# Dividing VectorE's steps into parts at the waits for its own results, and a new order of the parts

### Which function is being tuned?

```python
x = ln(x + attn16(x))                       # A: softmax attention, 16 heads of 16
x = ln(x + xattn16(x, ctx))                 # B: 77 keys
x = ln(x + bitlinear_mlp(x))                #    activations quantized to 8 bits, ternary weights, silu gate
x = ln(x + rotary_attn16(x))                # C: the same attention with rotary q and k
D = pairwise_euclidean(ctx, x)              # 77 x 256, per batch entry
R[i, j] = D[i, j] + min(R[i-1, j], R[i, j-1], R[i-1, j-1])     # time warping
x = ln(x + expand(ctx, backtrack(R)))       # each ctx row is added to the columns of its stretch of the path
x = ln(x + routed_attn16(x))                # D: normalized q and k, 15 routed heads (3 chosen) and shared ones
```

### What does the change do?

Each VectorE step has a list of its signals; a "|" in the list now divides the step into parts. The order of VectorE has one mark for each part, and a step is a generator that gives the turn back at each division; the wait stands at the start of the next part. Steps of one part are as before: the two score reductions of "max" and "max2" among them. Two waits at the end of a step (of "hq" and "down") move into the next step of the chain that needs them. The orders of all five engines are new; VectorE's grows from about 830 to about 1,430 marks.

```diff
 def line_of(phases, engine, nb):
-    left = [iter([(phase, step) for step in chain(phase, b) if takes_part(step, engine)]) for phase, b in chains_of(phases, nb)]
+    left = [iter([(phase, step, i) for step in chain(phase, b) if takes_part(step, engine)
+                  for i in range(len(parts(step, engine)))]) for phase, b in chains_of(phases, nb)]
...
+def parts(step, engine):
+
+    out = [[]]
+    for x in told(step, engine):
+        if x == "|":
+            out.append([])
+        else:
+            out[-1].append(x)
+    return out
...
-            "rot": ["dve_step", "k_rotated"] if att == "A3" else ["norms2"],
+            "rot": ["dve_step", "|", "k_rotated"] if att == "A3" else ["norms2"],
             "max": ["max_done"] * 2, "max2": ["max_done"] * 2, "shift": ["q_shifted"],
...
+            "norm": ["dve_step", "|", "normed"] + ["|", "x_used"] * (att == "A1" and step[-1] == 1),
...
+            "down": ["down_taken"], "ln": ["dve_step", "|"] * 2 + ["var_ready"],
+            "fq": ["dve_step", "|"] * 3 + ["scales_ready", "|", "dve_step", "|", "xq_ready"],
+            "gu": ["gated", "|", "hid_ready"], "hq": ["dve_step", "|"] * 3 + ["scale_ready"], "dist": ["dist_ready"],
+            "start": ["dve_step", "|", "warp_started"],
+            "row": ["dve_step", "|"] * (step[-1] > 0 and step[-1] % PART == 0) + ["low_ready", "|", "row_ready"],
+            "choice": ["dve_step", "compared"], "code": ["dve_step", "|", "codes_ready"],
+            "cross": ["dve_step", "|"] * 6 + ["ends_met"],
+            "back": ["found_ready", "|", "turn_ready"], "turns": ["rear_turned"], "columns": ["dve_step", "|", "columns_made", "|", "columns_placed"],
+            "gate": ["logits_taken", "|", "logits_ready"], "mix": ["dve_step", "|"] * 5 + ["mixed"],
...
+                def hold(self, ins, name):
+
+                    n = self.seen.get(name, 0)
+                    self.tell(ins, name, self.step)
+                    yield
+                    self.wait(name, self.step, nth=n)
...
+            def walk_parts(eng, engine, do):
+                reached, going = {}, {}
+                for phase, step, part in lines[engine]:
+                    if part == 0:
+                        ck = Clock(eng, reached)
+                        ck.move(phase, step)
+                        going[phase, step[2]] = do[phase](ck, step)
+                    ended = next(going[phase, step[2]], "ended") == "ended"
...
-                            ck.link(dve.tensor_tensor(low, above(t)[:, 0:W], above(t)[:, 1:W + 1], ALU.min), "low_ready")
+                            yield from ck.hold(dve.tensor_tensor(low, above(t)[:, 0:W], above(t)[:, 1:W + 1], ALU.min), "low_ready")
...
-                            link(ck, dve.reciprocal(rc[s][:, t, :].unsqueeze(2), o[:, :, HD:HD + 1]))
+                            yield from hold(ck, dve.reciprocal(rc[s][:, t, :].unsqueeze(2), o[:, :, HD:HD + 1]))
```

Of VectorE's order, a stretch of pass B and one of the warping, before and after:

```diff
-            "6aaab6aab7abb77baacbbaaadccbbaaabbcabaadcbbbcaabbcebddecceeccbbcfdddfcccccddceddefdeccgdddfeedddfefegfgeddffhgeeeggffhhg"
+            "baaaadcbbbbbbbbcaaaabbbbcebbbbddecccceccccbbebcccccbdfcddfccccccccccccddddcccceeddddfddddddeccccgdddfdddddeeeeddddddddfe"
...
-            "nlnnkmmllmmllooomolmmmmnnmnnppppoYYoYnYYYYYYYYYYYYmYYYnYYnmYnnYYYYYnYpYYYYYYpYYYYmYnYYYoYYoYmYYoYYnYYYYoYYYoYYnYnooYoYYp"
+            "YYYYYYYYYmYYYoYYmYYYnYYYYYYYoYnYmYYoYYYmYYYYYYYYnYnYYYYoYYYYYYYYYYYnoonYYoYYnYYoYYYYYYYYYYYYYYYYYYYYYYYYnYYYYYYpYYYYYYYY"
```

More of the change, by code:

```diff
@@ L350, in signals, with told @@
 def signals(step, engine):
+    return [x for x in told(step, engine) if x != "|"]
+def parts(step, engine):
[6 more added lines that the diff above has]
+    return out
+def told(step, engine):
     kind, att = step[0], step[1]
@@ L369, in signals @@
[L369 to L372, removed]
@@ L373, in signals @@
-            "cross": ["dve_step"] * 6 + ["ends_met"],
-            "back": ["found_ready", "turn_ready"], "turns": ["rear_turned"], "columns": ["dve_step", "columns_made", "columns_placed"],
-            "gate": ["logits_taken", "logits_ready"], "mix": ["dve_step"] * 5 + ["mixed"],
+            "norm": ["dve_step", "|", "normed"] + ["|", "x_used"] * (att == "A1" and step[-1] == 1),
+            "sum": ["summed"], "mean": ["mean_taken", "|", "dve_step", "|", "scale_found"],
+            "round": ["dve_step", "|"] * 2 + ["weights_rounded"],
@@ L428, in __init__ @@
         for engine, line in lines.items():
-            for _, step in line:
-                seen = {}
-                for x in signals(step, engine):
+            told_before = {}
+            for _, step, part in line:
+                seen = told_before.setdefault(step, {})
+                for x in parts(step, engine)[part]:
                     self.total[x] += 1
@@ L435, in __init__ @@
         in_bank, cores, uses = [None] * BANKS, [], 0
-        for _, step in lines["pe"]:
+        for _, step, _ in lines["pe"]:
             for use in bank_uses(step):
@@ L693, in segment, with __init__ @@
             class Clock:
-                def __init__(self, eng):
-                    self.eng, self.step, self.seen, self.s, self.turn, self.reached = eng, None, {}, None, None, {}
+                def __init__(self, eng, reached):
+                    self.eng, self.step, self.seen, self.s, self.turn, self.reached = eng, None, {}, None, None, reached
                 def move(self, phase, step):
@@ L763, in walk @@
             def walk(eng, engine, do):
-                ck = Clock(eng)
-                for phase, step in lines[engine]:
+                ck = Clock(eng, {})
+                for phase, step, _ in lines[engine]:
                     ck.move(phase, step)
                     do[phase](ck, step)
+            def walk_parts(eng, engine, do):
[6 more added lines that the diff above has]
+                    ended = next(going[phase, step[2]], "ended") == "ended"
+                    assert ended == (part == len(parts(step, engine)) - 1), step
             def alone(eng):
@@ L897, in do @@
                                     dve.wait_ge(sems["turn_ready"], ck.at("turn_ready", ("back", "W", g - 1, 0)))
-                            ck.link(dve.memset(cost[:, 0, 0:LAG + 1, :], BIG), "dve_step")
+                            yield from ck.hold(dve.memset(cost[:, 0, 0:LAG + 1, :], BIG), "dve_step")
                             ck.tell(dve.tensor_copy(cost[0:32, 0, 0:2, 0:1], edge[:, 0:2].unsqueeze(2)), "warp_started", step)
-                            if ck.due("warp_started", step):
-                                dve.wait_ge(sems["warp_started"], ck.at("warp_started", step))
                         elif kind == "row":
@@ L959, in do @@
                                 ins = dve.tensor_copy(turn[32 * q:32 * q + 32, BACK:BACK + 1], turn[0:32, BACK:BACK + 1])
-                            ck.link(ins, "dve_step")
+                            yield from ck.hold(ins, "dve_step")
                             ck.tell(dve.tensor_copy(found[0:96, :, W:W + 1],
@@ L1033, in do @@
                             ck.wait_bank_full(step)
-                            ck.link(dve.tensor_scalar(scale, ck.bank(step)[:, 0:1], 1.0 / (HID * D), EPS, ALU.mult, ALU.max),
+                            yield from ck.hold(dve.tensor_scalar(scale, ck.bank(step)[:, 0:1], 1.0 / (HID * D), EPS, ALU.mult, ALU.max),
                                     "mean_taken")
-                            ck.link(dve.reciprocal(inverse, scale), "dve_step")
+                            yield from ck.hold(dve.reciprocal(inverse, scale), "dve_step")
                             ck.tell(dve.reciprocal(wq_inv[:, i:i + 1], inverse), "scale_found", step)
@@ L1045, in do @@
                                     dve.tensor_scalar(wq_up[:], wq_inv[:, 1:2], 1.0 / QMAX, None, ALU.mult)
-                            ck.link(dve.tensor_scalar(part, part, inverse, MAGIC, ALU.mult, ALU.add), "dve_step")
-                            ck.link(dve.tensor_scalar(part, part, MAGIC, 1.0, ALU.subtract, ALU.min), "dve_step")
+                            yield from ck.hold(dve.tensor_scalar(part, part, inverse, MAGIC, ALU.mult, ALU.add), "dve_step")
+                            yield from ck.hold(dve.tensor_scalar(part, part, MAGIC, 1.0, ALU.subtract, ALU.min), "dve_step")
                             ck.tell(dve.tensor_scalar(flat[i][:, j * cols:(j + 1) * cols], part, -1.0, None, ALU.max),
@@ L1647, in vector_steps, with hold @@
                 def vector_steps(dve):
-                    def link(ck, ins):
-                        ck.link(ins, "dve_step")
+                    def hold(ck, ins):
+                        yield from ck.hold(ins, "dve_step")
                     def do(ck, step):
@@ L1664, in do @@
                                 dve.wait_ge(sems["q_tokens"], ck.at("q_tokens", ("k", att, b)))
-                            rotate(dve, qr[s][:, 1], qk[s][:, 1], r3[s][:], lambda ins: link(ck, ins),
```

(26 more changed lines are left out.)

96 lines of the change are left out of this document (55 added, 41 removed).

### Where does the old version spend its time?

One profiled execution on the slowest core, in us unless ns is written; L12 is line 12 of the kernel. 1 busy time (PEld: TensorE's weight loads), 2 busy tenths in 40 slices (PEclk: granted clock), 3 DMA queues, 4 the chain that ended last, 5 costly groups with the idle time before them and its releaser, 6 DMA issues.

```text
span 1015.5 us, 18308 instructions; the slowest of 8 cores (1002.7 to 1015.5 us)
## 1 busy us (share of the span) xinstructions
PE 807.2 (79%) x6870; PEld 487.2 (48%) x6870; DVE 772.5 (76%) x1975; ACT 596.3 (59%) x1350; POOL 228.2 (22%) x265
## 2 busy tenths in 40 slices
PE   0799999999788997788899866556868763899985
PEld 0555465555455554464466533223645331565553
DVE  4579777567867888798666888997588998867674
ACT  1454575676856667627464666466447667456653
POOL 1000011122100221282132320100270710285302
PEclk9889899999999898799999987786968775999998
DMA  3823000211100000210010000000200000100001
GB/s 55 192 86 115 2 22 1 82 34 52 39 1 2 1 33 1 85 43 10 20 47 23 10 28 6 4 27 21 81 7 6 2 13 1 38 25 25 2 1 42
DMA packets 24592, 32.57 MB, mean 32 GB/s; under 512 B 7974, under 2 KB 12830, under 8 KB 24120
## 3 DMA queue, kind: packets, MB, share of 16 engines
q1 hardware_dynamic: 24504, 31.40, 11.0%
HBM read 22.35 MB, written 9.05 MB: 31 GB/s over the span
## 4 chain that ended last, share of the span: by engine, by line
PE 49%; DVE 23%; ACT 20%; issue 3%; POOL 0%; DMA 0%; DVEq 0%; POOLq 0%; ACTq 0%
PE pj L1229 9%; PE pj L1262 9%; ACT pr L1501 9%; PE pj L1292 8%; DVE mp L1694 7%; PE pj L1218 6%; PE pj L1369 3%; PE pj L1270 2%; PE pj L1239 2%; DVE found L980 2%; DVE cost L921 2%; PE pj L1344 2%; DVE turn L989 2%; PE pj L1405 2%; PE pj L1356 1%
## 5 line engine op out<-in xcount | busy, mean ns | idle before, releaser
L1694 DVE TENSOR_REDUCE mp<-pj 128x2 f32<-128x512 f32 (+1 forms) x448 | 265.4, 652 | 38.0 <-PE pj L1344 35.3
L1501 ACT ACTIVATE pr<-pj 128x512 f32<-128x512 f32 (+1 forms) x448 | 230.1, 608 | 81.6 <-PE pj L1270 79.9
L1292 PE MATMUL pj<-pr,v 128*32 128x256 f32 (+1 forms) x1792 | 129.6, 434 | 11.6 <-ACT pr L1501 11.2
L1292 PEld LDWEIGHTS pj<-pr,v 128*32 128x32 f32 (+1 forms) x1792 | 57.3, 121 | 64.7 <-issue 21.6
L1603 POOL TENSOR_TENSOR Dnrm<-Dnrm,power 128x32 f32<-128x32 f32 x8 | 43.5, 5436 | 59.1 <-DVE Dnrm L1670 59.1
L1262 PE MATMUL pj<-Dq,Dk 32*128 32x512 f32 x256 | 51.6, 717 | 2.4 <-DVE mp L1694 1.0
L1262 PE MATMUL pj<-Cq,Ck 32*128 32x512 f32 x256 | 51.2, 693 | 2.2 <-ACT pr L1501 2.2
L1262 PE MATMUL pj<-Aq,Ak 32*128 32x512 f32 x256 | 49.6, 659 | 0.7 <-ACT pr L1501 0.5
L1635 POOL TENSOR_TENSOR Arstd<-Ave,power 128x2 f32<-128x2 f32 x8 | 5.6, 703 | 188.7 <-DVE Ave L1767 188.7
L921 DVE TENSOR_TENSOR_SCAN cost<-kept,cost,raw 128x64 f32<-128x64 f32 x96 | 39.4, 410 | 8.6 <-ACT cost L873 5.1
L1635 POOL TENSOR_TENSOR Brstd<-Bve,power 128x2 f32<-128x2 f32 x16 | 11.2, 702 | 151.9 <-DVE Bve L1767 151.9
(11 more groups left out here) (306 smaller groups left out, 1986.1 us busy)
## 6 DMA issues: line engine op xcount, KB each, us to landing
Ax0T<-in_xT SPq DMA_DIRECT2D x8, 256.0 KB, 5.7
Ax<-in_x SPq DMA_DIRECT2D x8, 256.0 KB, 4.8
x_A_scratch<-Ax SPq DMA_DIRECT2D x8, 256.0 KB, 2.3
Bx<-x_A_scratch SPq DMA_DIRECT2D x8, 256.0 KB, 3.2
x_B_scratch<-Bx SPq DMA_DIRECT2D x8, 256.0 KB, 2.0
Cx<-x_B_scratch SPq DMA_DIRECT2D x8, 256.0 KB, 2.6
x_C_scratch<-Cqr SPq DMA_DIRECT2D x8, 256.0 KB, 2.0
Dx<-x_C_scratch SPq DMA_DIRECT2D x8, 256.0 KB
```

Source lines behind the costliest of these rows:

```text
L1292: ins = pe.matmul(ck.bank(step)[r:r + VW, at:at + S], vv[s][0:n, i, h, :], probs, start=(i == 0), stop=(i == len(tiles_) - 1), skip_group_ ...
L1501: ck.tell(act.activation(dst, ck.bank(scored + (bank,))[0:n, :], ACT.Exp, scale=HD ** -0.5), "probs_ready", step)
L1694: ins = dve.tensor_reduce(dst, src, AX.X, ALU.max, negate=True)
```

### How long did it take before?

| | before |
|---|---|
| median of 3 runs | 1016.49 us |
| profiled execution, its own time | 1017.38 us |
| its span on the slowest core (core 4) | 1015.5 us |
| spans of the 8 cores | 1002.7 to 1015.5 us |
| TensorE busy | 807.2 us (79%) |
| VectorE busy | 772.5 us (76%) |
| ScalarE busy | 596.3 us (59%) |
| GpSimd busy | 228.2 us (22%) |
| granted TensorE clock, mean of core 4 | 0.892 |

### What was expected?

VectorE was taken to set the pace only in places, TensorE ending 49% of the chain; 150 x 0.11 = 16 us of VectorE time, rather less than half counting, less a little for the clock, gave some 8 us: 1008 us, between 995 and 1019.

### Did it help?

Run time went up by 1.6%.

The changed kernel is slower. Its six runs have a median of 1043.72 us (1028.56 to 1051.15), the six of the kernel before 1022.26 us (1014.1 to 1031.75); the compared runs give a ratio of **1.0156, 95% interval 1.0097 to 1.0215**, that is 10 to 22 us and most likely 16. The medians also hold runs in a slow state (a lower granted clock, some per cent longer), and the ratio compares the fast runs alone. The profiled execution took 1031.56 us with a span of 1029.8 us.

What follows compares the result with a forecast made beforehand.

Steps and rivals of the forecast that it cites:

- the count and the price of the waits: Inside VectorE steps: about 600 places waiting for their own result, 0.11 us each; one in four newly filled, 16 us.
- Rather less than half of that lies where VectorE sets the pace, and TensorE's clock gives a little back: some 8 us.: Of 16 us VectorE time saved, rather less than half counts; with TensorE's clock giving a little back, some 8 us.
- The way to the other side that the prediction named: Divided VectorE chains' second halves come later; TensorE or ScalarE pay about 40 times 0.5 us: some 1037 us.

### Why was the prediction wrong?

The prediction was 1008 us, between 995 and 1019, a gain of 8 us. The kernel got about 16 us slower (ratio 1.0156, 1.0097 to 1.0215). That is within the 2% that was held likeliest, at 0.75, but on the other side.

**What held: the count and the price of the waits.** The prediction counted some 600 places inside steps, where VectorE waits for its own result, and 0.11 us at each, and guessed that one in four, 150, would be filled. The kernel after has 131 filled, so the guess came out close. At one of them the next, foreign instruction starts 0.15 us after a reciprocal of 0.23 us, an overlap of 0.08 us as read before. 131 × 0.11 is 14 us, and that much VectorE did save: from core 7 before to core 6 after, its idle time at the 600 places fell from 34 to 27 us and its busy time from 774.5 to 766.2 us. With the parts of every step put together again in the otherwise unchanged new orders, undisturbed cores (those whose pair had a mean granted clock of at least 0.88; the spans here are medians) took 1026.5 us instead of 1014.5. So dividing and filling are worth some 12 us in these orders, where the forecast had 8; this holds for orders made for it, and putting the parts together also moves second halves ahead of other work.

**The step that failed: "Rather less than half of that lies where VectorE sets the pace, and TensorE's clock gives a little back: some 8 us."** The forecast gain was 16 us of VectorE time, of which rather less than half was to count, and a little from a faster clock. So the sum had only VectorE's saved waits and that little in it. The orders of all five engines are new, and the sum took every other wait, and the clock, for at least as good as before. Neither was: on undisturbed cores the orders cost more than the filling brought, 6.5 us in all, and a lower clock took some 9 us more on the slowest core.

**Main cause: the new orders of the engines, not the divided steps.** The changed code with the old orders took 1007.6 us on undisturbed cores, as the kernel before (1008.0). With the new orders such cores took 18.5 us more without a filled place (1026.5) and 6.5 us more with the filling (1014.5). This loss comes from the second warp's stretch, 739 to 870 us: with new orders there alone these cores took 1016.1 us (ratio 1.0064, 1.0032 to 1.0097), with new orders only ahead of it 1006.0. In the stretch, new orders of TensorE, ScalarE and GpSimd with VectorE's old one took 1024.3 us. With the new orders there, what one sees is VectorE waiting: for the scores of TensorE 8.3 us in a window of 91 us of one core instead of 1.8. To put back one swap of TensorE, and then one of VectorE, moved the wait to other reductions and to ScalarE's part of the rows and left the time at 1016.7 and 1016.2 us. So neither of these two moves sets the loss by itself; which of the moved steps do wasn't found.

**Second cause, and on the slowest core the larger part: the clock did the opposite of what was forecast.** The rest, by subtraction some 9 of 16 us, is a stretch of 155 to 160 us in which TensorE was granted 0.81 of its clock; six of eight cores had it in the profile after. In the runs of the changed kernel, cores of pairs with a mean clock of 0.86 to 0.88 took 1028.75 us (median), undisturbed ones 1014.5. The stretch is more frequent with the new orders ahead of 739 us: in runs of kernels with these, 51 of 92 pairs of cores had a mean clock below 0.88 (11 of them below 0.86); with the old orders of all engines there, 39 of 268 (19 below 0.86). The counts depend on the rounds as well. In one set of rounds it was 21 of 36 against 15 of 44, with 12 of 28 for the kernel before alone; in another 13 of 32 against 12 of 116. The place tells more: a stretch at 0.81 of 150 us or more that begins 390 to 430 us after the first matmul is on 9 of 16 pairs in the profiles with the new orders there, and on 1 of 24 with the old ones. So that these orders make it frequent at this place is shown; how they do is open. The old orders with VectorE's neighbours merely exchanged had 7 of 16 pairs below 0.88, without this stretch in their profile.

**The way to the other side that the prediction named**, second halves held up by foreign parts at 40 × 0.5 us, is real but isn't what happened here. With the second parts simply exchanged with their neighbours in the old order, 201 places filled, the kernel took 1025.3 us on undisturbed cores, 17.7 us more than with the old orders alone, close to the 20 us named. In the changed kernel foreign parts do stand unready between two halves (39 us of VectorE's idle time on one core, 2.43 us in one code step), yet putting the parts of every step together, which takes them all out, made it slower by 12 us. That single ones cost time isn't excluded.

**What the profile before could have told.** TensorE was 49% of the chain that ended last, VectorE 23%. A change that reorders TensorE and ScalarE needed a term for them, at least a wider range on the slow side: the loss in the second warp's stretch lies where VectorE was busy for 86.30 of 100 us, so that waits added there for other engines are hard to make up.

### What carries over to other kernels?

When a change brings new fixed orders for several engines, price the orders apart from the feature: the new code with the old order is one run, and here it showed that the feature itself was free. Before filling a gap of 0.03 us of an in-order engine, ask who waits for the second half and whether the filler is ready: the same device went with 12 us less in an order made for it and 17.7 us more in one that wasn't. Both times that a wait was taken out here, another one turned up and the time stayed, so look at the end of the stretch, not at the wait.

### What did the runs show of the hardware?

Not expected was the third clock. The granted clock stood at 0.81, between 1.2 and 2.4 GHz, for 153 to 163 us at a time (short falls to 0.5 included) on every core that had more than a touch of it; the kernel before shows touches of 3 to 13 us on six cores. It hit pairs of cores: in the profile after cores 0 to 5, and not 6 and 7 of the same die as 4 and 5. In the run of the changed code with all old orders it came right after the start, 7 us behind the first matmul, on cores 4 and 5 alone. A window of core 4 of that run:

```profile
core 4: us, PE busy (x) PEld busy (x) DVE busy (x) ACT busy (x) POOL busy (x), PEclk, DMA share, GB/s
40.00:90.00 50.00, 46.71 (x356) 27.69 (x356) 36.53 (x67) 25.55 (x47) 1.80 (x3) 0.79 0.25 67
```

Its mean there is 0.79. The stretch ended at 198 us of the trace while TensorE was at work: from 198 to 270 us the core's clock was 1.00 with TensorE busy for 66.41 of 72 us. The core took 1025.6 us, 18 us more than the 1007.6 of the undisturbed cores of that kernel; in the changed kernel, where the stretch lies some 416 us later, cores of slowed pairs (0.86 to 0.88) took 14 us more than undisturbed ones.

The Trainium skill, page "TensorE: Matmul & The Clock Gate", section "Part 1: The HAM clock gate", tells of a peak-current limiter that takes a whole die to 13/16 of the clock. The level agrees, 13/16 is 0.8125 and the rows show 0.81; the extent doesn't, since on one die core 4 had 0.77 and core 6 had 0.93 in the same window, 466 to 519 us of their traces. Whether the limiter of that page is what these rows show can't be told from them.
